# A seven-product gated MLP: the sum P1 + P6 + P7 formed once by VectorE in PSUM

## The diff under test

VectorE adds P7 to the bank BY (P1 + P6) and writes the sum to BZ, before P5; P4 is added to BZ by TensorE, and BZ is then u of tile 1. ScalarE's copy from BY to BZ, the tile u1 and VectorE's sum into u1 are gone. ScalarE copies P7 out of BV as soon as P7 is done. P5 waits for the new sum (`v_done`) in place of the copy. The product with silu reads BZ from PSUM.

```diff
 # TensorE
-                    pe.wait_ge(u_copied, n + 1)
+                    pe.wait_ge(v_done, n + 1)
                     product(BY, S1, T1, n, False).then_inc(p_done[5], 1)
 # ScalarE
-                    act.wait_ge(p_done[6], n + 1)
+                    act.wait_ge(p_done[7], n + 1)
                     if n > 0:
-                        act.wait_ge(u1_done, n)
-                    nc.scalar.copy(gu_ps[:, BZ, :], gu_ps[:, BY, :]).then_inc(u_copied, 1)
+                        act.wait_ge(u2_done, n)
+                    nc.scalar.copy(p7_sb[:], gu_ps[:, BV, :]).then_inc(p7_copied, 1)
                     if n == 0:
                         hi_token(0, B22)
+                        hi_raws(1)
                     if 0 < n < NF - 1:
                         hi_sums(n + 1)
-                    act.wait_ge(p_done[7], n + 1)
-                    nc.scalar.copy(p7_sb[:], gu_ps[:, BV, :]).then_inc(p7_copied, 1)
-                    if n == 0:
-                        hi_raws(1)
 # VectorE
             def scale_u(t, n):
-                u = (u1, u2[:, n % 2])[t]
+                u = (gu_ps[:, BZ, :], u2[:, n % 2])[t]
...
-            def add_u1(n):
-                dve.wait_ge(p_done[4], n + 1)
+            def add_v(n):
+                dve.wait_ge(p_done[6], n + 1)
+                dve.wait_ge(p7_copied, n + 1)
                 if n > 0:
                     dve.wait_ge(h_done[0], n)
-                nc.vector.tensor_tensor(u1[:], p7_sb[:], gu_ps[:, BZ, :], ALU.add).then_inc(u1_done, 1)
+                nc.vector.tensor_tensor(gu_ps[:, BZ, :], p7_sb[:], gu_ps[:, BY, :], ALU.add).then_inc(v_done, 1)
 
             def multiply(t, n):
-                h, u = ((h1, u1), (h2, u2[:, n % 2]))[t]
+                h, u = ((h1, gu_ps[:, BZ, :]), (h2, u2[:, n % 2]))[t]
                 dve.wait_ge((s1_done, s2_done)[t], n + 1)
-                dve.wait_ge((u1_done, u2_done)[t], n + 1)
+                dve.wait_ge((p_done[4], u2_done)[t], n + 1)
...
                 if 0 < n < NF - 1:
                     weight_sums(n + 1)
                     lo_raws_first(n + 1)
-                    lo_sums(n + 1)
                 if ("sum", n) in prepared:
                     weight_sums(prepared["sum", n])
-                if n < NU:
-                    add_u2(n)
+                add_v(n)
+                if 0 < n < NF - 1:
+                    lo_sums(n + 1)
+                add_u2(n)
                 if n >= 2 and (n - 2) % NF == NF - 1:
                     scale(0, n - 2)
...
                     if n > 0:
                         rest_h(0, n - 1)
-                    add_u1(n)
                     if n > 0:
                         rest_h(1, n - 1)
                     multiply(0, n)
```

More of the change, by code:

```diff
@@ L71, in moe_program @@
         p7_sb = sb("p7_sb", [P, TB])
-        u1 = sb("u1", [P, TB])
         u2 = sb("u2", [P, 2, TB])
@@ L119, in moe_program @@
         p1_copied = sem("p1_copied")
-        u_copied = sem("u_copied")
+        v_done = sem("v_done")
         p7_copied = sem("p7_copied")
@@ L123, in moe_program @@
         s2_done = sem("s2_done")
-        u1_done = sem("u1_done")
         u2_done = sem("u2_done")
```

## What the kernel has to compute

```
h = x                                        # 64 x 64 x 256, float32
g = einsum('bsd,edf->ebsf', h, Wg)           # 8 experts, F = 1024
u = einsum('bsd,edf->ebsf', h, Wu)
expert_outs = einsum('ebsf,efd->ebsd', silu(g) * u, Wd)
expert_output = einsum('be,ebsd->bsd', gating_probs, expert_outs)
shared = einsum('bsf,fd->bsd', silu(h @ Sg) * (h @ Su), Sd)
out = x + (1 - sg) * expert_output + sg * shared
```

## Baseline

| | before |
|---|---|
| median of 3 runs | 2179.39 us (2179.24 to 2179.42) |
| profiled execution, its own time | 2179.86 us |
| its span | 2178.1 us |
| PE busy | 2167.4 us (100%), x9528 |
| PEld busy | 1790.1 us (82%) |
| DVE busy | 1450.9 us (67%), x2373 |
| ACT busy | 1185.4 us (54%), x2190 |
| mean granted TensorE clock | 1.0 |
| chain that ended last | PE 96%, DMA 1%, DVE 1%, ACT 1% |

### One profiled run, no edit

One profiled execution on the slowest core, in us unless ns is written; L12 is line 12 of the kernel. 1 busy time (PEld: TensorE's weight loads), 2 busy tenths in 40 slices (PEclk: granted clock), 3 DMA queues, 4 the chain that ended last, 5 costly groups with the idle time before them and its releaser, 6 DMA issues.

```text
span 2178.1 us, 27766 instructions
## 1 busy us (share of the span) xinstructions
PE 2167.4 (100%) x9528; PEld 1790.1 (82%) x9528; DVE 1450.9 (67%) x2373; ACT 1185.4 (54%) x2190; POOL 0.2 (0%) x4
## 2 busy tenths in 40 slices
PE   9999999999999999999999999999999999999999
PEld 7888888888888888888888888888888888888887
DVE  8887657666667666665676567665666566765557
ACT  6656555554555555555555555555555555545454
POOL 0000000000000000000000000000000000000000
PEclk9999999999999999999999999999999999999999
DMA  5444932574355724484356634483257435572200
GB/s 215 170 185 159 372 127 108 193 291 172 147 193 185 295 91 166 151 297 164 139 193 235 239 132 173 160 316 127 100 193 291 172 147 192 194 281 89 97 30 39
DMA packets 65789, 393.21 MB, mean 181 GB/s; under 512 B 7472, under 2 KB 7472, under 8 KB 52784
## 3 DMA queue, kind: packets, MB, share of 16 engines
q1 hardware_dynamic: 65504, 390.92, 48.0%
q10 hardware_dynamic: 144, 0.52, 0.1%
HBM read 263.49 MB, written 130.02 MB: 181 GB/s over the span
## 4 chain that ended last, share of the span: by engine, by line
PE 96%; DMA 1%; DVE 1%; ACT 1%; issue 0%; DVEq 0%; ACTq 0%
PE gu_ps L328 20%; PE gu_ps L330 20%; PE gu_ps L329 20%; PE down_ps L337 12%; PE down_ps L339 12%; PE down_ps L338 12%; DMA w_scratch<-split 1%; ACT xop L437 0%; DMA stage<-w 0%; DVE w_lo L508 0%; ACT gu_ps L467 0%; ACT h L501 0%; DVE h_lo L508 0%; DVE u L584 0%; DVE h L626 0%
## 5 line engine op out<-in xcount | busy, mean ns | idle before, releaser
L328 PE MATMUL gu_ps<-xop,w_hi 128*128 128x512 f32 x2016 | 786.9, 390 | 4.2 <-ACT gu_ps L467 1.6
L329 PE MATMUL gu_ps<-xop,w_lo 128*128 128x512 f32 x2016 | 785.4, 390 | 0.0
L330 PE MATMUL gu_ps<-xop,w_hi 128*128 128x512 f32 x2016 | 785.4, 390 | 0.0
L612 DVE TENSOR_TENSOR u<-p_sb,gu_ps 128x512 f32<-128x512 f32 x288 | 198.1, 688 | 646.2 <-PE gu_ps L330 645.5
L501 ACT ACTIVATE h<-gu_ps 128x512 f32<-128x512 f32 x288 | 172.3, 598 | 539.9 <-PE gu_ps L330 539.9
L328 PEld LDWEIGHTS gu_ps<-xop,w_hi 128*128 128x128 f32 x2016 | 378.6, 188 | 88.3 <-ACT gu_ps L467 4.5
L337 PE MATMUL down_ps<-h_hi,w_hi 128*128 128x512 f32 x1152 | 449.0, 390 | 1.4 <-DVE work L595 0.7
L339 PE MATMUL down_ps<-h_lo,w_hi 128*128 128x512 f32 x1152 | 448.8, 390 | 0.0
L338 PE MATMUL down_ps<-h_hi,w_lo 128*128 128x512 f32 x1152 | 448.8, 390 | 0.0
L330 PEld LDWEIGHTS gu_ps<-xop,w_hi 128*128 128x128 f32 x2016 | 378.6, 188 | 78.4
L329 PEld LDWEIGHTS gu_ps<-xop,w_lo 128*128 128x128 f32 x2016 | 378.7, 188 | 77.5
(11 more groups left out here) (34 smaller groups left out, 528.5 us busy)
## 6 DMA issues: line engine op xcount, KB each, us to landing
xop<-x_scratch SPq DMA_DIRECT2D x32, 3584.0 KB, 14.0
w_scratch<-split SPq DMA_DIRECT2D x128, 576.0 KB, 4.6
w_hi<-w_scratch SPq DMA_DIRECT2D x64, 576.0 KB, 6.9
w_lo<-w_scratch SPq DMA_DIRECT2D x64, 576.0 KB, 8.6
acc_scratch<-out_acc SPq DMA_DIRECT2D x32, 1024.0 KB, 6.6
out_acc<-acc_scratch SPq DMA_DIRECT2D x32, 1024.0 KB
stage<-w SPq DMA_DIRECT2D x72, 384.0 KB, 3.6
x_scratch<-xop SPq DMA_DIRECT2D x4, 3584.0 KB, 13.6
```

The lines of the kernel that those rows point to most:

```text
L328: nc.tensor.matmul(out, w_hi[:, s, c], xop[:, x, b, 0], start=first, stop=False, skip_group_check=True)
L329: nc.tensor.matmul(out, w_lo[:, s, c], xop[:, x, b, 0], start=False, stop=False, skip_group_check=True)
L330: return nc.tensor.matmul(out, w_hi[:, s, c], xop[:, x, b, 1], start=False, stop=True, skip_group_check=True)
L612: nc.vector.tensor_tensor(u2[:, n % 2], p7_sb[:], gu_ps[:, BY, :], ALU.add).then_inc(u2_done, 1)
```

## A guess before measuring

The prediction took TensorE to bound the kernel (busy 2167.4 of 2178.1 us). To 2179 us it added stalls of 33, 42 and 10 us (85 us), 6 us for first units and 4 us for restarts: 2274 us, range 2255 to 2290.

## Measured

The edit cost 4.3% of the run time.

The changed kernel takes 2272.6 us (median of 4, 2271.71 to 2273.6) against 2179.33 us, a ratio of 1.0427 (95% interval 1.0415 to 1.044): 93.3 us more. The likeliest case was put at 2274 us, range 2255 to 2290.

The account below looks back on a forecast made before the run.

Parts of the forecast that it names:

- TensorE bounds the kernel, so ScalarE's copy was worth nothing: Whole kernel: TensorE busy 2167.4 of 2178.1 us; removing ScalarE's 0.57 us copy of P1 + P6 does not set the end.
- An ordinary unit does not stall: Ordinary units: the new sum between P6 and P5 ends at 607.09, before P5's weight load, 0.24 us to spare.
- The sum that is gone gives VectorE back only 0.6 us, and only in the third unit of a group: Third unit of a group: one sum less ahead ends the second scaling about 0.6 us earlier, at 630.09.
- the hope that VectorE would reach the new sum in time: Units with other VectorE work: stalls hidden, work being moved ahead by the removed sum; kernel stays at 2179 us, chance 0.02.
- TensorE in order: Between P6 and P5: where VectorE still has other work, the new sum comes late and TensorE waits.
- The three places and their sizes: Units with VectorE work ahead of the new sum: 0.95 us 35 times, 1.75 us 24 times, 0.63 us 16 times; 85 us.
- 4 us for restarting TensorE: Stalled units: restarting TensorE 75 times adds 4 us.
- 6 us for the first units: First units: weight sums and token parts crowd VectorE, adding 6 us.
- The granted clock: Whole kernel: the written prediction names no clock and has no term for it.

## Afterwards

### Why the prediction was right, and where its terms missed

**The main cause.** The loss of 93.3 us (2179.3 to 2272.6) is the place of the new sum in VectorE's order. The sum must have ended when P5's weights are to be loaded, about 1 us after P6 is done (in the kernel before, last matmul of P6 to 606.36, load of P5 at 607.33), and in some 75 of 288 units VectorE still had a scaling, an accumulate, low parts or weight sums ahead of it. With the same operations, but the second scaling and the low parts moved behind the new sum and the weight sums behind the sum of P5, the kernel took 2185.05 us: 87.5 of the 93.3 us came back. With only the weight sums moved it took 2235.3 us, with only the second scaling moved 2237.23 us, and in both the stalls shrank or went in the units where the moved work had stood ahead, and stayed in the rest. The part of the change that keeps u of tile 1 in PSUM, made alone in the kernel before, took 2179.29 us and so costs nothing.

**TensorE bounds the kernel, so ScalarE's copy was worth nothing: right.** ScalarE's busy time fell by 113 us, and the ordinary units did not become shorter for it.

**An ordinary unit does not stall: right.** The forecast was 0.24 us to spare, the trace shows 0.23 (sum ended at 619.63, weight load of P5 at 619.86), and outside the places named below and the first units all but four of some 200 units kept their length within 0.05 us. This is why the loss is no price per unit.

**The sum that is gone gives VectorE back only 0.6 us, and only in the third unit of a group: right.** The forecast held this against the hope that VectorE would reach the new sum in time. From the sum of P5 to the end of the second scaling it is 7.29 us before (623.40 to 630.69):

```profile
623.40 0.69 DVE L612 TENSOR_TENSOR u<-p_sb,gu_ps 128x512 f32<-128x512 f32 x1 [2.10 <-PE gu_ps L330]
```

and 6.69 after (658.89 to 665.58), with the new sum right behind:

```profile
658.89 0.69 DVE L607 TENSOR_TENSOR u<-p_sb,gu_ps 128x512 f32<-128x512 f32 x1 [1.34 <-PE gu_ps L328]
...
664.36 1.22 DVE L590 TENSOR_TENSOR work<-down_ps,coef 128x1024 f32<-128x1024 f32 x1
665.50 0.69 DVE L614 TENSOR_TENSOR gu_ps<-p_sb,gu_ps 128x512 f32<-128x512 f32 x1
```

In the fourth and seventh units VectorE waits for ScalarE's silu ahead of its last product with it (idle 0.26 us before, 0.88 to 0.90 us after), so the time saved there went into that wait.

**TensorE in order: right.** The forecast let TensorE wait for the new sum rather than pull other products forward. After the last matmul ahead of P5 at 610.73 the next one is P5's at 612.47; the down products, which don't need the new sum, did not come forward. The Trainium skill, "TensorE: Matmul & The Clock Gate", "The mechanism", says that matmuls start and end in program order; this trace agrees.

**The three places and their sizes: right, each a little too large.** The places are the third unit of a group (behind the second scaling), the fourth in 24 of 36 groups (behind accumulate, low parts and weight sums) and the seventh in 16 groups (behind low parts and weight sums). Forecast 0.95, 1.75 and 0.63 us; measured 0.88, 1.67 and 0.49 us a time, so 79 us where 85 were forecast. The sum was taken to start when the operation ahead of it ends, but it starts 0.09 us earlier (weight sums at 611.00 + 0.81 = 611.81, the new sum at 611.72). And when P5 comes late, its first matmul is listed with its weight load, both at 612.47, and the sum of P5 follows the load by 1.00 us (613.47) instead of 1.11.

**4 us for restarting TensorE: wrong.** A restart cost no time of its own. P5's load starts 0.06 us after the new sum ends (611.72 + 0.69 = 612.41, load at 612.47), and the 0.11 us above more than make up for it.

**6 us for the first units: right in size.** It is 6.5 us up to the ninth unit. Work on tokens and weights does stand right ahead of the new sum there, but no run moved it.

**The granted clock: missed.** The forecast had it at full all the way. It fell to half three times, for about 1.5 us each time, 4 to 5 us in all, and some 3 to 4 us more lie in units for which no stall was forecast. That these misses and the two terms that were too large (6 and 4 us) cancel is luck, and it is why the total came within 1.4 us; the terms are good to about 5 us each.

### What to carry to other kernels

An operation that the bounding engine waits for has a deadline inside the unit. Before it is moved to another engine, look at each kind of unit for what stands ahead of it in that engine's order: here VectorE's 67% busy and an ordinary unit with 0.23 us to spare said nothing about the 75 units with periodic work. And periodic work with a late deadline (scaling, preparation of weights) belongs behind the sums with an early one: moving it took the loss from 93.3 to 5.8 us here. It did not turn the loss into a gain: what the change removes stood on engines that did not set the time.

### What was not expected of the hardware

In three places an idle time of TensorE of about 2 us (1.95, 1.95 and 2.02) was followed by its clock at half. The windows of the changed kernel (busy time of PE, PEld, DVE, ACT, POOL in each, granted clock, share and rate of DMA), around the fourth unit of the second group:

```profile
104.00:106.00 2.00, 0.20 (x1) 0.00 (x0) 1.97 (x6) 0.60 (x1) 0.00 (x0) 1.00 0.52 71
106.00:108.00 2.00, 1.85 (x6) 1.48 (x7) 0.85 (x3) 0.00 (x0) 0.00 (x0) 0.72 0.96 379
108.00:110.00 2.00, 2.00 (x7) 1.54 (x6) 1.74 (x3) 0.00 (x0) 0.00 (x0) 0.50 1.05 443
110.00:112.00 2.00, 2.00 (x10) 1.66 (x9) 0.00 (x0) 0.52 (x2) 0.00 (x0) 0.93 0.29 123
```

and its timeline of TensorE there:

```profile
106.15 0.50 PE L326 MATMUL gu_ps<-xop,w_hi 128*128 128x512 f32 x1 [1.95 <-DVE gu_ps L614]
...
107.00 0.63 PE L326 MATMUL gu_ps<-xop,w_hi 128*128 128x512 f32 x1
107.43 0.63 PE L327 MATMUL gu_ps<-xop,w_lo 128*128 128x512 f32 x1
```

During the idle time the clock still stands at 1.00. After it, with TensorE at work again, it falls to 0.50, that is 1.2 GHz instead of 2.4, and matmuls start 0.43 us apart instead of 0.23. The fifth unit, which most of the slow matmuls belong to, took 9.03 us; with the second scaling moved, which takes away a gap of 0.61 us in the third unit, it took 7.52 us at full clock, so about 1.5 us is the clock's. The clock also fell behind the idle time of 1.95 us in the fourth unit of the third group (granted 0.50 from 176 to 178 us) and behind this one in the third unit of the last group (0.50 from 2220 to 2222 us):

```profile
2219.74 0.79 PE L326 MATMUL gu_ps<-xop,w_hi 128*128 128x512 f32 x1 [2.02 <-DVE gu_ps L614]
```

The length of the gap alone does not decide it. With the second scaling moved, the same unit has a gap of the same 1.95 us:

```profile
105.33 0.50 PE L326 MATMUL gu_ps<-xop,w_hi 128*128 128x512 f32 x1 [1.95 <-DVE gu_ps L614]
105.67 0.39 PE L327 MATMUL gu_ps<-xop,w_lo 128*128 128x512 f32 x1
105.90 0.39 PE L328 MATMUL gu_ps<-xop,w_hi 128*128 128x512 f32 x1
```

and its granted clock is 1.00 in every window from 102 to 110 us. With the weight sums moved, the third unit of the last group still has its idle time of 2.02 us, and there too the clock stays at 1.00. Within the changed kernel the three are the longest idle times of TensorE: the one of 1.87 us ahead of P5 in the ninth unit, and those of 1.34 to 1.35 us in the other 22 fourth units, kept the full clock. What else tells the three places from the others was not tried. It is also not fixed by the kernel alone: with the weight sums moved, three executions had a mean granted clock of 1.0 and took 2235.3 us, and a fourth had 0.998 and took 2237.23 us. The three stretches go far to explain why the moves of one part gave back about 5 us more than the stalls of their own units: the profiled executions of the kernels with work moved have a mean granted clock of 1.0, where the changed kernel has 0.998 in all four.
